# TensorE's loop over the six middle chunks of the attention layer, written out chunk by chunk

## The chip, the core and the metric

The kernel runs on one core of one Trainium2 chip. The metric is the device time of one execution in microseconds (us). Three runs of the kernel before gave 1672.66, 1675.54 and 1678.0 us, so the median is 1675.54 us. The profile shows one further execution, of 1675.7 us; its span from the first to the last instruction is 1673.9 us.

## The reference, cut to what matters

Four graph layers follow each other, each with a residual sum and a layer norm, over 4096 nodes with 128 features. The change lies in the third layer, which is graph attention with four heads of 32 features:

```python
C = alpha_src[None, :, :] + alpha_dst[:, None, :]
adj_t = adj_matrix.T[..., None]
tau = adj_t * jnp.exp(jnp.maximum(0.2 * C, C))
tau_sum = jnp.sum(tau, axis=1, keepdims=True)
att_weights = tau / tau_sum
z = jnp.einsum('mnh,nhf->mhf', adj_t * att_weights, h_prime)
return z.reshape(n, heads * f_out) + bias
```

For every destination node m the layer sums `tau` over all source nodes n (the denominator), and `adj * tau * h_prime` over the same nodes (the numerator). Everything is in fp32.

## The kernel before

The program is written engine by engine: each engine has its own list of instructions, and they meet only at counting semaphores. The layers are called L0 to L3 in the code; L2 is the attention layer. The 4096 destinations of a layer are cut into 8 chunks (`NCH`) of 512 columns, numbered 0 to 7, and the sources into 32 tiles (`NT`) of 128 rows, numbered `nt`.

In one chunk of L2, each tile `nt` goes through four engines. SyncE loads the adjacency in blocks of four tiles into `ring`. VectorE makes `tau` for the four heads, one instruction each (L1298), from rows held in four PSUM banks. GpSimd multiplies `tau` by the adjacency into `tau2`, one instruction for two or three heads at once (L356). ScalarE squares the masked heads and the adjacency (L895, L900, L903). TensorE multiplies twelve times into PSUM: four products for the denominators (`l2_den`, L576 to L578), four for sums that the masked heads need (`l2_low_sums`, L589 to L601) and four for the numerators (`l2_num`, L619). An fp32 product stands in the trace as two weight loads and two matmuls.

`tau` and `tau2` have four slots each (`NTAU`). The last product of a tile raises `l2_mult`, and VectorE, ScalarE and GpSimd wait for it before they write a slot again. So a TensorE that falls back by more than the slots allow stops VectorE, then GpSimd.

A chunk has a tail and a preparation, both run inside the next or the same pass over the tiles. The tail of chunk c runs within chunk c+1: ScalarE takes the sums out of PSUM (`l2_take`, L862 to L865), TensorE transposes and projects them (`l2_tail_low` after tile 2, `l2_tail_numerators` after tile 6, `l2_transpose` after 16, `l2_project` after 18), and VectorE reads the results in PSUM. The preparation spreads the next chunk's destination terms (`l2_spread`, L454, at tiles 21, 23, 25 and 27). Chunk 0 has no tail, chunk 7 no preparation.

All engines run over the chunks in hardware loops, `Fori`. TensorE's code for chunks 0 and 7 is written out and chunks 1 to 6 are a loop (L645); ScalarE's loop is over the same six chunks (L931); VectorE's (L1344) and GpSimd's (L362) are over 1 to 7. In a loop the chunk number is a register, so the semaphore values that TensorE waits for are worked out by register instructions (L574, L588, L596, L638). The three other loops of TensorE are L0's (L450), L1's (L523) and L3's (L674). The order on each engine is the order of the code.

Of the kernel before, what the change touches and what calls it, by code (L numbers as in the profile page):

```python
# [17 lines left out]
NCH = N // CH  # L18
# [59 lines left out]
def gnn_layers_kernel(nc, adjT, adj, x_nat, x_T, wpack, cpack, rpack, out):  # L78
# [5 lines left out]
    with ctx:  # L84
# [297 lines left out]
        def _(pe):  # L382
# [239 lines left out]
            def l2_chunk(c, tail, prepare):  # L622
                for nt in range(NT):
                    l2_den(c, nt, tail)
                    l2_low_sums(c, nt, tail)
                    l2_num(c, nt, tail)
                    if tail and nt == 2:
                        l2_tail_low(c - 1)
                    if tail and nt == 6:
                        l2_tail_numerators(c - 1)  # L630
                    if tail and nt == 16:
                        l2_transpose(c - 1)
                    if tail and nt == 18:
                        l2_project(c - 1)
                    if prepare and nt in (21, 23, 25, 27):
                        if tail and nt == 21:
                            pe.wait_ge(l2_h, c)
                        pe.wait_ge(l2_vnext, (c + 1) * HEADS + (nt - 21) // 2)  # L638
                        l2_spread(c + 1, (nt - 21) // 2, bank[6])
# [2 lines left out]
            pe.wait_ge(l2_consts, 1)  # L642
            pe.wait_ge(s_sel, 1)
            l2_chunk(0, tail=False, prepare=True)
            with pe.Fori(1, NCH - 1) as c:  # L645
                l2_chunk(c, tail=True, prepare=True)
            l2_chunk(NCH - 1, tail=True, prepare=False)
            l2_tail_low(NCH - 1)
# [803 lines left out]
```

## Time and profile before

| what | value |
|---|---|
| median of 3 runs | 1675.54 us (1672.66 to 1678.0) |
| profiled execution | 1675.7 us, span 1673.9 us |
| attention layer, GpSimd's first to last multiplication | 597.67 to 1383.76 us |
| chunks 2 to 6 of it, each | 99.57 to 102.23 us |
| chunk 1 of it | 93.54 us |
| TensorE busy, whole span | 1540.0 us (92%) |
| VectorE, GpSimd busy, whole span | 1487.4 us (89%), 871.9 us (52%) |

The profile lists instructions by engine with their times, the idle time ahead of each, and what ended that idle time, as far as semaphore events tell. A busy share over the whole span mixes four layers that have different limits, so a stretch of one layer has to be looked at by itself. Matmuls overlap in the record, so a high busy share of TensorE is no proof that it works at its peak. The granted clock is a share of TensorE's upper level, 2.4 GHz: 1.00 is that level and 0.50 is 1.2 GHz. A row of a stretch gives its bounds and length in us, then the busy time and, in brackets, the number of instructions of TensorE's matmuls (PE), its weight loads (PEld), VectorE (DVE), ScalarE (ACT) and GpSimd (POOL), then the granted clock, the busy share of the DMA engines and GB/s. A row of a wait names who waited for whom, then us in total, how often, and the longest.

### The profile page before, as it was taken

What the parts mean: (1) busy time and instruction counts of PE and PEld (TensorE: products, weight loads), DVE (VectorE), ACT (ScalarE), POOL (GpSimd) and SP (SyncE); (2) the same over time, 40 slices, a digit from 0 to 9 for tenths busy, and PEclk for the clock granted to TensorE, in tenths of its full rate; (3) what the DMA queues carried; (4) which work ended last, traced back from release to release, by engine and by line L of the source; (5) the groups of instructions that cost most, each with busy time, mean ns of one, the idle gap of its engine ahead of it and who ended that gap; (6) DMA issues with size and microseconds to landing.
All of it is one profiled execution on the core that took longest, in us unless ns stands there. A gap on an engine that the chain in (4) does not pass through costs nothing. (4 is left out here: it accounts for less than half of the span.)

```text
span 1673.9 us, 24852 instructions
## 1 busy us (share of the span) xinstructions
PE 1540.0 (92%) x8502; PEld 584.7 (35%) x8502; DVE 1487.4 (89%) x2080; ACT 1016.8 (61%) x1224; POOL 871.9 (52%) x303
## 2 busy tenths in 40 slices
PE   7999998999999779998998989989899995988887
PEld 3444444444444322322322222232222222433333
DVE  5788888899999789898997979989899998999996
ACT  1000006999999755655555555546556548999995
POOL 0010011111111279999898989989899992111210
PEclk9999999999999879999999999999999997999999
DMA  9778788888888512222221222222122224777661
GB/s 385 249 284 280 275 284 306 312 336 330 323 314 320 209 73 77 102 79 100 76 88 65 101 77 88 89 77 101 68 86 101 86 92 194 277 263 270 263 269 45
DMA packets 43864, 310.32 MB, mean 185 GB/s; under 512 B 4993, under 2 KB 4994, under 8 KB 6658
## 3 DMA queue, kind: packets, MB, share of 16 engines
q1 hardware_dynamic: 39026, 273.91, 44.6%
q10 hardware_dynamic: 4752, 35.13, 5.2%
q8 instruction: 70, 1.15, 0.3%
q14 instruction: 16, 0.13, 0.0%
HBM read 273.37 MB, written 35.65 MB: 185 GB/s over the span
## 5 line engine op out<-in xcount | busy, mean ns | idle before, releaser
L356 POOL TENSOR_TENSOR work<-work,ring 128x1536 f32<-128x1536 f32 (+1 forms) x256 | 745.0, 2946 | 52.2 <-DVE work L1298 52.0
L1298 DVE SCALAR_TENSOR_TENSOR work<-ps,wn,ring 128x512 f32<-128x512 f32 x1024 | 680.4, 742 | 57.5 <-PE ps L619 57.2
L619 PE MATMUL ps<-work,gat 128*32 128x512 f32 x1280 | 274.7, 606 | 13.9 <-POOL work L356 13.9
L589 PE MATMUL ps<-work,gat 128*32 128x512 f32 x512 | 266.6, 603 | 20.1 <-issue 13.3
L576 PE MATMUL ps<-work,en 128*1 128x512 f32 x1024 | 270.1, 600 | 13.3 <-DVE work L1298 13.3
L619 PE MATMUL ps<-work,wp 128*32 128x512 f32 x512 | 267.2, 604 | 0.0
L601 PE MATMUL ps<-ring,wd_a 128*3 128x512 f32 x512 | 266.4, 602 | 0.0
L578 PE MATMUL ps<-work,wd_m 128*3 128x512 f32 x512 | 265.2, 600 | 0.0
L577 PE MATMUL ps<-work,wd_h 128*2 128x512 f32 x512 | 265.2, 600 | 0.0
L666 PE MATMUL ps<-work,xt 128*128 128x512 f32 x512 | 228.6, 601 | 27.2 <-ACT work L953 25.4
L900 ACT ACTIVATE work<-work 128x512 f32<-128x512 f32 x256 | 161.1, 629 | 140.2 <-DVE work L1298 138.9
L405 PE MATMUL ps<-ring,xa 128*128 128x512 f32 x512 | 230.1, 606 | 7.8 <-DMA ring<-in_adjT_dram 7.3
L405 PE MATMUL ps<-ring,xb 128*128 128x512 f32 x512 | 229.2, 599 | 8.4 <-ACT agg L792 8.4
L342 POOL TENSOR_TENSOR xa<-stage,bc 128x512 f32 x8 | 38.3, 4783 | 256.2 <-DVE stage L1065 256.2
L338 POOL COPY xb<-stage 128x512 f32 x8 | 22.3, 2783 | 247.9 <-DVE stage L1065 247.9
L666 PEld LDWEIGHTS ps<-work,xt 128*128 128x128 f32 x512 | 95.7, 191 | 155.4 <-issue 125.4
L405 PEld LDWEIGHTS ps<-ring,xa 128*128 128x128 f32 x512 | 97.5, 194 | 123.6 <-issue 113.8
L1110 DVE TENSOR_TENSOR work<-work,ring 128x2048 f32<-128x2048 f32 x56 | 130.2, 2325 | 10.9 <-DMA ring<-in_adjT_dram 9.6
L405 PEld LDWEIGHTS ps<-ring,xb 128*128 128x128 f32 x512 | 96.3, 192 | 122.8 <-issue 122.6
L370 POOL TENSOR_TENSOR t<-xt,sdg 128x512 f32 (+1 forms) x8 | 21.6, 2698 | 219.8 <-DVE ve L1046 195.4
L593 PE MATMUL ps<-work,attd 128*32 128x512 f32 x256 | 131.0, 593 | 0.0
L619 PE MATMUL ps<-work,t 128*32 128x512 f32 x256 | 130.7, 592 | 0.0
(207 smaller groups left out, 2857.4 us busy)
## 6 DMA issues: line engine op xcount, KB each, us to landing
ring<-in_adjT_dram SPq DMA_DIRECT2D x160, 1024.0 KB, 4.9
ring<-in_adj_dram SPq DMA_DIRECT2D x64, 1024.0 KB, 4.8
s_kept<-work ACTq DMA_DIRECT2D x32, 1024.0 KB, 5.6
work<-s_kept SPq DMA_DIRECT2D x32, 1024.0 KB, 4.8
out_dram<-stage SPq DMA_DIRECT2D x8, 256.0 KB, 5.4
xt<-in_x_T_dram ACTq DMA_DIRECT2D x1, 1536.0 KB, 8.1
xa<-in_x_nat_dram SPq DMA_DIRECT2D x1, 1024.0 KB, 13.5
wp<-in_wpack_dram SPq DMA_DIRECT2D x1, 704.0 KB, 16.1
```

Of the source, the lines that this page charges most:

```text
L356: nc.gpsimd.tensor_tensor(tau2[:, nt % NTAU, 0:k, :], tau[:, nt % NTAU, 0:k, :], a.unsqueeze(1).broadcast_to([P, k, CH]), ALU.mult).then_i ...
L405: last = mm(bank[0], x[:, jt * P:(jt + 1) * P], ring[:, b % RING, t, :], start=(jt == 0), stop=(jt == NT - 1))
L576: mm(bank[5][h * FO:h * FO + 1, :], en[:, nt, h:h + 1], tau[:, slot, h, :], **flags)
L577: mm(bank[5][HALF * FO:HALF * FO + 2, :], wd_h[:, nt, :], tau[:, slot, HALF, :], **flags)
L578: mm(bank[5][MASKED * FO:MASKED * FO + 3, :], wd_m[:, nt, :], tau[:, slot, MASKED, :], start=(nt == 0), stop=False)
L589: mm(bank[7][0:FO, :], g_m, tau2[:, slot, MASKED, :], **flags)
L593: mm(bank[7][2 * FO:3 * FO, :], neg_h[:, nt // 2 * FO:(nt // 2 + 1) * FO], tau2[:, slot, HALF, :], start=False, stop=(nt == NT - 1))
L601: last = mm(bank[5][MASKED * FO:MASKED * FO + 3, :], wd_a[:, nt, :], a, start=False, stop=(nt == NT - 1))
L619: last = mm(bank[4][h * FO:(h + 1) * FO, :], g, tau2[:, slot, h, :], **flags)
L666: last = mm(sum_bank(c), xt[:, jt * P:(jt + 1) * P], inv[:, b, t * CH:(t + 1) * CH], start=(jt == 0), stop=(jt == NT - 1))
L900: fn(tau2[:, slot, MASKED, :], tau[:, slot, MASKED, :], ACT.Square).then_inc(l2_c_sq, 1)
L1298: v.scalar_tensor_tensor(out=tau[:, nt % NTAU, h, :], in0=bank[h], scalar=wn[:, nt, h:h + 1], in1=a, op1=ALU.mult, op0=ALU.is_lt if h == M ...
```

## The change

One line: the hardware loop over chunks 1 to 6 becomes a Python loop, which emits the chunk's code six times.

```diff
             l2_chunk(0, tail=False, prepare=True)
-            with pe.Fori(1, NCH - 1) as c:
+            for c in range(1, NCH - 1):
                 l2_chunk(c, tail=True, prepare=True)
             l2_chunk(NCH - 1, tail=True, prepare=False)
```

The instructions of VectorE, ScalarE, GpSimd and SyncE are the same in both kernels. TensorE's list has 1142 rows of equal instructions before and 2648 now.

At the start of the loop, on TensorE, these rows stand before (`en`, `wd_h` and `wd_m` are the weights of the denominators, `gat` and `wp` those of the sums and numerators, `work` holds `tau` and `tau2`, and `rows` is one of the four buffers of the squared adjacency):

```order
L619 MATMUL ps<-work,wp 32x512
L645 UNCONDITIONAL_BRANCH
L574 ISA
L576 MATMUL ps<-work,en 1x512 x2
L577 MATMUL ps<-work,wd_h 2x512
L578 MATMUL ps<-work,wd_m 3x512
L588 ISA
L589 MATMUL ps<-work,gat 32x512
L596 REGISTER_ALU
L597 MATMUL ps<-rows,gat 32x512
```

At the same place, the end of chunk 0 and the start of chunk 1, these stand now:

```order
L619 MATMUL ps<-work,wp 32x512
L576 MATMUL ps<-work,en 1x512 x2
L577 MATMUL ps<-work,wd_h 2x512
L578 MATMUL ps<-work,wd_m 3x512
L589 MATMUL ps<-work,gat 32x512
L597 MATMUL ps<-rows,gat 32x512
```

The matmuls keep their order, and the branch and the register instructions between them are gone.

At the end of the loop, on TensorE, the last tile's numerators are followed before by the count and the branch back to the loop's first row, and then by chunk 7 (`t` holds weights of the numerators of odd tiles):

```order
L619 MATMUL ps<-work,gat 32x512 x2
L619 MATMUL ps<-work,t 32x512
L619 MATMUL ps<-work,wp 32x512
L645 REGISTER_ALU
L645 COMPARE_AND_BRANCH
L576 MATMUL ps<-work,en 1x512 x2
L577 MATMUL ps<-work,wd_h 2x512
L578 MATMUL ps<-work,wd_m 3x512
```

Now the end of chunk 1 runs on into chunk 2, and so for each chunk up to 7:

```order
L619 MATMUL ps<-work,gat 32x512 x2
L619 MATMUL ps<-work,t 32x512
L619 MATMUL ps<-work,wp 32x512
L576 MATMUL ps<-work,en 1x512 x2
L577 MATMUL ps<-work,wd_h 2x512
L578 MATMUL ps<-work,wd_m 3x512
```

Five branches that were taken (from chunks 1 to 5 back to the loop's start) and one that was not (from chunk 6 on to chunk 7) are no longer there.

## Rows read from the trace of the kernel before

**Rows 1.** The page: busy us and share of each engine.

```profile
PE 1540.0 (92%) x8502; PEld 584.7 (35%) x8502; DVE 1487.4 (89%) x2080; ACT 1016.8 (61%) x1224; POOL 871.9 (52%) x303
```

**Rows 2.** Stretches: chunks 1 to 7, cut at GpSimd's first multiplication of each.

```profile
690.28:783.82 93.54, 92.60 (x812) 28.14 (x808) 89.41 (x149) 55.04 (x100) 92.86 (x34) 1.00 0.26 91
783.82:884.12 100.30, 94.94 (x816) 27.91 (x811) 89.72 (x149) 55.34 (x100) 92.90 (x33) 0.97 0.24 85
884.12:986.26 102.14, 95.20 (x815) 28.06 (x811) 89.73 (x149) 55.35 (x100) 92.91 (x34) 0.97 0.23 84
986.26:1088.49 102.23, 95.37 (x814) 28.09 (x810) 89.73 (x149) 55.33 (x100) 92.91 (x33) 0.97 0.24 84
1088.49:1188.06 99.57, 94.33 (x815) 28.62 (x811) 89.74 (x149) 55.33 (x100) 92.89 (x34) 0.98 0.24 86
1188.06:1287.90 99.84, 93.99 (x816) 27.81 (x812) 89.65 (x149) 55.35 (x100) 92.85 (x34) 0.98 0.25 86
1287.90:1383.76 95.86, 91.49 (x824) 27.27 (x816) 92.64 (x144) 51.42 (x92) 95.02 (x33) 1.00 0.26 89
```

**Rows 3.** Waits of VectorE and GpSimd within chunk 2.

```profile
DVE work L1298 <- PE ps L619: 9.0, 5, 6.2
...
POOL work L356 <- DVE work L1298: 7.4, 5, 3.7
```

**Rows 4.** Waits of GpSimd within chunk 1, then within chunk 7.

```profile
POOL work L356 <- DVE work L1298: 0.7, 2, 0.4
...
POOL work L356 <- DVE work L1298: 0.8, 2, 0.6
```

**Rows 5.** Waits of GpSimd's multiplications for VectorE, whole span.

```profile
POOL work L356 <- DVE work L1298: 52.0, 32, 11.0
```

**Rows 6.** Timeline of TensorE after the first branch: start us, length, idle before.

```profile
787.92 0.60 PE L576 MATMUL ps<-work,en 128*1 128x512 f32 x2 [0.95 <-DVE work L1298]
...
792.43 1.06 PE L589 MATMUL ps<-work,gat 128*32 128x512 f32 x1 [3.47 <-ACT work L903]
```

**Rows 7.** Waits of TensorE's matmuls, whole span, lines L576 and L589.

```profile
PE ps L576 <- DVE work L1298: 13.3, 6, 7.9
PE ps L589 <- issue: 13.3, 3, 4.8
...
PE ps L589 <- ACT work L903: 6.8, 2, 3.5
```

**Rows 8.** Loop branches, ns min/median/max: TensorE in L2, L3, L0; ScalarE in L2.

```profile
L645 PEldq COMPARE_BRANCH  x6: 83/3342/3721, 784.3 to 1288.4; - x6
...
L674 PEldq COMPARE_BRANCH  x7: 76/208/231, 1462.3 to 1657.9; - x7
...
L450 PEldq COMPARE_BRANCH  x6: 83/215/243, 98.1 to 247.7; - x6
...
L931 ACTq COMPARE_BRANCH  x6: 40/45/50, 778.8 to 1282.9; - x6
```

**Rows 9.** Instruction queue's packets, MB: 784.3 to 787.6 us, 788.9 to 792.4, 693 to 784.

```profile
q8 instruction: 1, 0.02, 1.8%
...
q8 instruction: 1, 0.02, 1.7%
...
q8 instruction: 7, 0.11, 0.5%
```

**Rows 10.** Stretches after the first and the fifth branch, and the one from there on.

```profile
790.50:797.20 6.70, 4.77 (x24) 1.69 (x28) 0.97 (x2) 2.21 (x5) 4.83 (x2) 0.50 0.12 48
...
1196.70:1200.00 3.30, 2.83 (x16) 1.15 (x20) 0.00 (x0) 0.00 (x0) 2.86 (x2) 0.50 0.02 7
1200.10:1387.70 187.60, 181.36 (x1604) 55.11 (x1596) 178.32 (x284) 103.77 (x184) 176.37 (x60) 1.00 0.26 87
```

**Rows 11.** Timeline of ScalarE after the first branch: start us, length.

```profile
788.66 0.64 ACT L903 ACTIVATE work<-work 128x512 f32<-128x512 f32 x1
```

**Rows 12.** The chain that ended last, its piece at the layer's end.

```profile
1383.82 1.11 PE ps L619 x8
```

## The prediction

> **What bounds the kernel now.** I read the page first: TensorE is busy for 92% of the span and VectorE for 89%, GpSimd for only 52% [rows 1]. Those are means over four layers, so the next view is the layer that the change touches, cut into its chunks at GpSimd's first multiplication of each [rows 2]. There GpSimd turns out to be the bound: its 32 multiplications take 92.85 to 92.91 us in each of chunks 1 to 6, and chunk 1 as a whole lasts 93.54 us. So chunk 1 has almost no air on GpSimd, and its waits there are 0.7 us [rows 4].
>
> Chunks 2 to 6 do the same work, with the same busy time on GpSimd to 0.1 us, and yet last 99.57 to 102.23 us. Chunk 7 has a tail but no preparation, and its GpSimd waits 0.8 us [rows 4]. Chunk 2 shows where the difference lies: GpSimd waits 7.4 us for VectorE, and VectorE 9.0 us for TensorE's numerators, one of these waits being 6.2 us long [rows 3]. VectorE waits there because the four slots are full: TensorE has not read them. The whole layer agrees: it has 52.0 us of such waits of GpSimd, and the longest, 11.0 us, is the layer's start, when nothing is there to multiply yet [rows 5]; 0.7 is chunk 1 and 0.8 chunk 7 [rows 4], which leaves about 39.5 us in chunks 2 to 6, or 7.9 us each.
>
> Why does TensorE fall back in exactly these five chunks? They are the ones that begin with a branch taken back to the loop's start (L645). The branch takes 3342 ns in the median, 83 ns the one time that it isn't taken, while the branches of TensorE's other loops take about 210 ns [rows 8]. After the first of them TensorE has 0.95 us without a matmul, does the four products of L576 to L578, and then stands still for 3.47 us before L589 [rows 6]. In each of these two pauses one packet of the instruction queue is fetched [rows 9]. The trace puts the second pause down to ScalarE's L903, but that had ended at 789.30 us, 3.1 us before TensorE went on [rows 11, 6], so it is not what was waited for. My reading: the loop's body (some 1620 matmuls and weight loads in a chunk [rows 2]) is longer than what TensorE keeps of its program, so each branch back has to fetch the start of the body again, twice in a row. The other loops of TensorE, with bodies much shorter than this one, don't pay that.
>
> **The pause also costs clock.** After the first and the fifth branch the granted clock is 0.50, the lower level of 1.2 GHz, for 6.7 and 3.3 us, each at one of the long pauses, and from the end of the second of these stretches it is 1.00 for 187.6 us [rows 10]. These stretches add up to 26.6 us over the five branches, 6.6 or 6.7 us three times and 3.3 twice.
>
> **The change part by part.** It removes the loop; the code of chunks 1 to 6 stands one behind the other, and the other engines' code does not change.
>
> (a) The five branches taken go, with both pauses. TensorE's idle time at them, from [rows 7]: the waits of L589 are 13.3 + 6.8 = 20.1 us in five pieces; those of L576 are 13.3 us in six, less 7.9 us for the layer's first, so 5.4 us. Together 25.5 us of standing still, and up to half of the 26.6 us at the lower clock, 13.3 us, on top: at most 38.8 us of TensorE's time. That is a bound from TensorE's side only.
>
> (b) What it is worth is read on GpSimd, the bound of these chunks. They last 100.30 + 102.14 + 102.23 + 99.57 + 99.84 = 504.08 us [rows 2]. Without a branch ahead of them they should last what chunk 1 lasts, 93.54 us, since chunk 1 has the same tail and preparation and is reached without a branch back. I take 93.7 us: chunk 1 follows a chunk that had no tail, while chunk 7 follows one with everything and has 0.1 us more waiting on GpSimd [rows 4]. 5 x 93.7 = 468.5 us, so the gain is 504.08 - 468.5 = 35.6 us. It lies under the 38.8 us of (a) and under the 39.5 us of waits, as it must. The bounds of a chunk: 92.9 us, GpSimd's own work without a wait, which gives 39.6 us; and 95.86 us, chunk 7 to the end of its last multiplication, which gives 24.8 us.
>
> (c) The register instructions that work out semaphore values go too, two or three to a tile. I take 0 for them: chunk 1 has them and chunk 7 has none, and GpSimd waits the same in both to 0.1 us [rows 4]. Their cover is GpSimd's 92.9 us a chunk; if that got shorter, they might show.
>
> (d) Added: five more copies of the body have to be fetched. The loop fetches its body anew in each pass anyway. In chunk 1, passed straight through, seven packets arrive in 91 us [rows 9], and GpSimd waits 0.7 us in all [rows 4]. I take 0; the first rival is the other end.
>
> (e) Late next, once the pauses are gone, is GpSimd itself, busy 92.9 of 93.7 us; VectorE follows with 89.4 to 89.7 us [rows 2]. Behind the layer nothing catches up: the chain to the end of the kernel starts from the last products of chunk 7 [rows 12], and what lies behind it moves forward as a whole.
>
> The sum against the profiled execution: 1675.7 - 35.6 = 1640.1 us. The median of the runs is 1675.54 us, 0.2 us less, so the prediction is 1640 us.
>
> **The rivals.** First, straight code is not free: each new packet of instructions could hold TensorE up, since no block of the copies has been run before. At the branches two packets cost 25.5 us in five places, so about 2.5 us of idle time each. With seven packets a chunk, 35 in the five chunks, that would be 35 x 2.5 = 88 us more, less the 35.6 us: 1728 us. It decides against the change from 1.0 us a packet. Against it stand chunks 1 and 7, which also run blocks for the first time and show no such wait [rows 4]. 3%.
>
> Second, ScalarE's loop goes back at the same five places, and the long pause could be its doing, as the trace names L903. Then only the short wait of L576 goes, 5.4 us [rows 7], and the time is 1670.3 us. Against it: ScalarE's branch takes 45 ns [rows 8], and L903 was done in time. 3%.
>
> Third, TensorE still holds the body's start when it branches, no fetch is needed, and the pause is something at a chunk's start that written-out code has too. The gain is 0 and the time 1675.7 us. Against it: chunks 1 and 7 start without the pause, and a packet arrives in each pause [rows 9]. 2%. The Trainium skill's page "Runtime: NRT & Kernel Launch", section "Instruction fetch mechanics", speaks for this rival in one figure, room for 2048 instructions on TensorE, which would hold this body; in the same section it speaks of a window of two blocks of 256, which would not, and of a stall where a taken branch leaves it. The trace's packets go with the two blocks. The page "Advanced Engine Details and Errata", section "Sequencer and Instruction Queues", gives about 108 ns for a compare-and-branch; by that price five branches would be worth 0.5 us and the time would be 1675.2 us, but the row of L645 has 3342 ns.
>
> Fourth, L3's loop now stands elsewhere in TensorE's list, and its start could fall out of what is kept. Its six branches back would then cost what L645's do, 25.5 / 5 = 5.1 us each, at most 31 us: down to a gain of 5 us, 1671 us, if L3 hid none of it; with half hidden, 1655 us. Against it: the loops of L0 and L3 stand at two different places now, and neither pays [rows 8]. 5%.
>
> **How the numbers follow.** The forecast has 87%. Its ends are the bounds of (b), 1675.54 - 39.6 = 1636 and 1675.54 - 24.8 = 1651 us, widened by what the three runs differ from their median, 2.9 us down, and by 1 us up, since the upper bound charges every chunk with chunk 7's end: 1633 to 1652 us. About one part in twenty of the forecast may still fall outside, so it holds some 82%, and the rivals are left out. A measurement of this kernel can tell about 0.3% from no change, which is 5 us. Faster by more than that: the forecast, the fourth rival and half of the second, 93%. Within it: the third and half of the second, with a little of the rest, 4%. Slower: the first, 3%.
>
> **What would show it.** In the changed kernel's stretches chunks 2 to 6 should each last 93.5 to 94 us and GpSimd should wait under 1 us in each; the granted clock should stay at 1.00 from chunk 1 to the layer's end; no matmul of L589 should wait more than 1 us; L3 should look as it does now. Wrong would be: a new idle time of TensorE about every 14 us (first rival), the 3 to 5 us wait still at each chunk's start (second, third), or branches of L674 above 1 us (fourth).

## The result, and the profile after

The changed kernel takes 1637.17 us (median of 4 runs, 1635.29 to 1638.72) against 1674.1 us before (4 runs in the same comparison): a ratio of 0.9776, 95% interval 0.9754 to 0.9797, or 36.9 us less. The prediction was 1640 us, from 1633 to 1652.

First the span in three parts: up to GpSimd's first multiplication of the attention layer, the layer, and what follows. Columns are those of [rows 2]. The kernel before:

```profile
0.00:597.67 597.67, 553.67 (x1506) 261.92 (x1510) 506.82 (x653) 324.24 (x283) 80.31 (x31) 0.97 0.79 296
597.67:1383.76 786.09, 746.68 (x6416) 217.99 (x6416) 717.50 (x1162) 434.29 (x779) 744.95 (x256) 0.98 0.24 85
1383.76:1673.90 290.14, 239.64 (x584) 104.82 (x584) 263.11 (x267) 258.25 (x162) 46.65 (x17) 0.95 0.60 228
```

The changed kernel:

```profile
0.00:591.60 591.60, 547.70 (x1506) 259.44 (x1510) 506.81 (x653) 324.15 (x283) 80.29 (x32) 0.98 0.82 299
591.60:1342.45 750.85, 737.24 (x6416) 218.55 (x6416) 717.11 (x1162) 432.87 (x779) 744.69 (x256) 1.00 0.26 89
1342.45:1633.50 291.05, 241.66 (x584) 106.46 (x584) 262.94 (x267) 258.37 (x162) 46.62 (x16) 0.94 0.59 227
```

The layer is 35.2 us shorter, with the same work on every engine (GpSimd 744.95 and 744.69 us). The 6.1 us in the first part are not counted as the change's: the code up to there is the same, and in the profiles of experiments one to four, which leave it alone too, the layer starts between 594.6 and 596.9 us. Most of the 6.1 us is there by the first branch of L0's loop (98.1 us before, 93.5 now); why it varies stays open. So the two profiled executions differ by 40.4 us, more than the medians do. The part behind the layer is as long as before to 0.9 us.

Now the chunks, as [rows 2] shows them of before, here 1 to 7 of the changed kernel:

```profile
684.19:777.77 93.58, 92.64 (x812) 28.15 (x808) 89.45 (x149) 55.05 (x100) 92.93 (x33) 1.00 0.26 91
777.77:871.53 93.76, 92.82 (x816) 28.20 (x812) 89.63 (x149) 55.07 (x100) 92.83 (x34) 1.00 0.26 91
871.53:965.30 93.77, 92.84 (x816) 28.21 (x812) 89.65 (x149) 55.05 (x100) 92.86 (x33) 1.00 0.26 91
965.30:1059.04 93.74, 92.80 (x814) 28.18 (x810) 89.62 (x149) 55.06 (x100) 92.82 (x33) 1.00 0.26 91
1059.04:1152.81 93.77, 92.84 (x815) 28.22 (x810) 89.64 (x149) 55.06 (x100) 92.86 (x33) 1.00 0.26 91
1152.81:1246.60 93.79, 92.84 (x816) 28.22 (x812) 89.66 (x149) 55.04 (x100) 92.89 (x33) 1.00 0.26 90
1246.60:1342.45 95.85, 91.49 (x824) 27.26 (x816) 92.64 (x144) 51.41 (x92) 94.92 (x33) 1.00 0.26 89
```

Chunks 2 to 6 last 93.74 to 93.79 us each, in sum 468.8 us where [rows 2] had 504.1. GpSimd is busy for 92.8 to 92.9 us of each, so it is the bound, with 0.9 us of waits left. Chunks 1 and 7, which had no branch back ahead of them, are what they were.

The waits of GpSimd's multiplications for VectorE, whole span, which answer to [rows 5]:

```profile
POOL work L356 <- DVE work L1298: 17.0, 15, 11.0
```

They fell from 52.0 to 17.0 us, and 11.0 us of the rest is the layer's start. On TensorE only the layer's first wait of L576 is left of [rows 7], and none of L589:

```profile
PE ps L576 <- DVE work L1298: 7.9, 1, 7.9
```

The granted clock, third from the right, over one stretch that holds all but the layer's first 6 us; it answers to [rows 10]:

```profile
597.30:1344.50 747.20, 732.82 (x6402) 217.97 (x6394) 713.46 (x1154) 430.81 (x776) 738.99 (x255) 1.00 0.26 90
```

A mean of 1.00 over 747 us could hide a short fall. The rows of the chunks above can't: each has 1.00, where one stretch of 3.3 us at the lower level made 0.98 of a chunk in [rows 2].

The chunk's code is fetched without being waited for. In chunk 2 six packets of the instruction queue arrive, where the kernel before had nine in each of its chunks 2 to 6, and over the whole span the page has 56 where the kernel before had 70, though the program is longer: some three packets at each branch back are no longer fetched. The view of the DMA queues in chunk 2 of the changed kernel (packets, MB, share):

```profile
q8 instruction: 6, 0.10, 0.4%
```

and the page's row for the whole span:

```profile
q8 instruction: 56, 0.92, 0.2%
```

### The profile page after: what moved, and what is told of

The parts are those of the page before. It is cut to its first block and busy times, and to the rows that moved or that the text cites. A ratio compares the mean times of both kernels' runs of the same rounds, so it can differ in the third digit from the quotient of the medians.

```text
span 1633.5 us, 24335 instructions
## 1 busy us (share of the span) xinstructions
PE 1526.6 (93%) x8502; PEld 584.4 (36%) x8502; DVE 1486.9 (91%) x2080; ACT 1015.4 (62%) x1224; POOL 871.6 (53%) x303
## 5 line engine op out<-in xcount | busy, mean ns | idle before, releaser
L576 PE MATMUL ps<-work,en 128*1 128x512 f32 x1024 | 273.2, 594 | 7.9 <-DVE work L1298 7.9
L619 PE MATMUL ps<-work,wp 128*32 128x512 f32 x512 | 263.2, 596 | 0.0
L601 PE MATMUL ps<-ring,wd_a 128*3 128x512 f32 x512 | 262.3, 594 | 0.0
L589 PE MATMUL ps<-work,gat 128*32 128x512 f32 x512 | 262.3, 594 | 0.0
L405 PE MATMUL ps<-ring,xa 128*128 128x512 f32 x512 | 226.2, 597 | 7.8 <-DMA ring<-in_adjT_dram 7.3
```

Of the source, the lines that this page charges most:

```text
L405: last = mm(bank[0], x[:, jt * P:(jt + 1) * P], ring[:, b % RING, t, :], start=(jt == 0), stop=(jt == NT - 1))
L576: mm(bank[5][h * FO:h * FO + 1, :], en[:, nt, h:h + 1], tau[:, slot, h, :], **flags)
L589: mm(bank[7][0:FO, :], g_m, tau2[:, slot, MASKED, :], **flags)
L601: last = mm(bank[5][MASKED * FO:MASKED * FO + 3, :], wd_a[:, nt, :], a, start=False, stop=(nt == NT - 1))
L619: last = mm(bank[4][h * FO:(h + 1) * FO, :], g, tau2[:, slot, h, :], **flags)
```

## The experiments

The theory under test, F: a branch back of TensorE costs when the start of its body is no longer held, so that it has to be fetched again; everything else in these chunks (registers, tails, ScalarE's own loop) is innocent. The rivals are ScalarE's loop (A), which went back at the same five places, and the register instructions (R), which left the program together with the branches.

**One: two chunks in a pass, two branches in place of five.**

```diff
-            with pe.Fori(1, NCH - 1) as c:
-                l2_chunk(c, tail=True, prepare=True)
+            with pe.Fori(0, 3) as i:
+                for k in range(2):
+                    l2_chunk(1 + 2 * i + k, tail=True, prepare=True)
```

> TensorE's loop over chunks 1 to 6 is kept, but a pass holds two chunks, so two branches back are taken in place of five. Theory F (each taken branch back to a body that is no longer held costs two fetches, and 5.9 to 8.5 us of chunk time): two chunks of 99.5 to 102.3 us (chunks 3 and 5), the other middle chunks 93.5 to 94 us, 1649 to 1654 us. Rival A (ScalarE's own loop, which still goes back five times, makes the long pause): five long chunks, 1670 to 1674 us. Rival R (the register instructions that work out semaphore values slow TensorE): five long chunks, about 1674 us.

Measured: 1652.54 us (1650.93 to 1654.21), ratio to the kernel before 0.987 (0.984 to 0.990). Chunks 1 to 6:

```profile
687.72:781.25 93.53, 92.58 (x809) 28.08 (x805) 89.41 (x149) 55.05 (x100) 92.84 (x33) 1.00 0.26 91
781.25:875.01 93.76, 92.81 (x812) 28.22 (x808) 89.64 (x149) 55.07 (x100) 92.83 (x33) 1.00 0.26 91
875.01:977.09 102.08, 95.35 (x814) 28.12 (x810) 89.75 (x149) 55.35 (x100) 93.05 (x33) 0.97 0.24 84
977.09:1070.86 93.77, 92.84 (x814) 28.23 (x810) 89.66 (x149) 55.05 (x100) 92.89 (x33) 1.00 0.25 91
1070.86:1172.41 101.55, 94.60 (x815) 27.89 (x811) 89.75 (x149) 55.37 (x100) 92.93 (x33) 0.97 0.23 84
1172.41:1266.19 93.78, 92.84 (x816) 28.21 (x812) 89.66 (x149) 55.06 (x100) 92.89 (x34) 1.00 0.25 91
```

Exactly the two chunks that begin with a branch back, 3 and 5, are long, and have the lower mean clock. Chunks 2, 4 and 6 have the same register instructions and the same ScalarE loop going back ahead of them, and are short: 93.76 to 93.78 us, as in the changed kernel, which has no register instructions there. A and R both wanted five long chunks, so this run speaks against both. That the register instructions are there is read from the trace, here for one of their lines in chunk 4:

```profile
L596 PEldq ALU_OP  x16: 32/32/32, 980.7 to 1067.1; - x16
```

**Two: three chunks in a pass, one branch.** The same edit with `pe.Fori(0, 2)`, `range(3)` and `1 + 3 * i + k`.

> A pass of TensorE's loop holds three chunks, so one branch back is taken, ahead of chunk 4. Theory F: chunk 4 alone is long, 99.5 to 102.3 us, 1643 to 1646 us. Rivals A and R: five long chunks, 1670 to 1674 us.

Measured: 1645.89 us (1643.62 to 1647.29), ratio 0.9826 (0.9796 to 0.9856). The waits of GpSimd's multiplications for VectorE are 24.3 us, 7.3 us over the changed kernel's, and the added ones fall in the one chunk behind the branch: chunk 4 has 8.1 us of them, the other middle chunks 0.9 each. It lasts 101.09 us, the chunks beside it 93.74 and 93.72. The waits over the whole span, then chunk 4:

```profile
POOL work L356 <- DVE work L1299: 24.3, 18, 11.0
...
970.58:1071.67 101.09, 94.48 (x816) 27.88 (x812) 89.72 (x149) 55.34 (x100) 92.95 (x33) 0.97 0.24 84
```

**Three: six loops of one pass each.** A branch a chunk stays, which is never taken. The register instructions were meant to stay too.

```diff
-            with pe.Fori(1, NCH - 1) as c:
-                l2_chunk(c, tail=True, prepare=True)
+            for k in range(1, NCH - 1):
+                with pe.Fori(k, k + 1) as c:
+                    l2_chunk(c, tail=True, prepare=True)
```

> Each of TensorE's chunks 1 to 6 is a hardware loop of its own with a single pass: the register instructions and one branch a chunk are still there, but no branch back is taken. Theory F: all middle chunks 93.5 to 94.2 us, 1635 to 1642 us. Rival R: five or six long chunks, about 1674 us. Rival A: says nothing of this kernel, except that with ScalarE's loop in place chunks 2 to 6 should stay long, 1660 to 1674 us.

Measured: 1638.28 us (1637.19 to 1640.15), ratio 0.9789 (0.9759 to 0.9818), the changed kernel's time to 1.1 us. The branches (ns min/median/max) and GpSimd's waits:

```profile
L646 PEldq COMPARE_BRANCH  x6: 67/67/76, 781.4 to 1250.2; - x6
```

```profile
POOL work L356 <- DVE work L1299: 17.0, 15, 11.0
```

So a branch that isn't taken costs nothing that can be measured here. Of R this run says nothing, against what was expected of it: its trace has no register instruction at L596, where the kernel before and the first experiment have 96, and none at L574 or L588 either. R is out by the first experiment, where chunks with all their register instructions and no branch back ahead of them are as short as in the changed kernel.

**Four: ScalarE's loop written out, TensorE's kept.**

```diff
-            with act.Fori(1, NCH - 1) as c:
-                o.enter(c, 1, 2)
+            for c in range(1, NCH - 1):
                 l2_chunk(c, tail=True, prepare=True)
-            o.leave(NCH - 2)
```

> The kernel before with ScalarE's loop over chunks 1 to 6 written out, TensorE's loop kept. Theory F: no change, 1672 to 1677 us, TensorE's five branches still 3.3 to 3.7 us. Rival A: the long pause at L589 goes, at least 15 us of the 35 us with it, 1640 to 1660 us. Rival R: no change.

Measured: 1676.52 us (1671.05 to 1679.64), ratio 1.0008 (0.9993 to 1.0024). TensorE's branches, and its waits at L589:

```profile
L645 PEldq COMPARE_BRANCH  x6: 83/3581/3812, 782.4 to 1288.5; - x6
```

```profile
PE ps L589 <- issue: 18.1, 4, 4.8
```

Nothing moved. A is out, and with it the trace's own word for the second pause, ScalarE's L903 in [rows 6]: here four of the five pauses are put down to "issue", which stands for nothing that the profile shows.

In order of branches taken, the times are 1673.59 us with five (the kernel before beside these runs), 1652.54 with two, 1645.89 with one and 1638.28 with none: 7.1, 7.1 and 7.6 us a branch over the last.

**Five and six: how long may a body be?** The prediction took it that TensorE keeps two packets of 256 instructions. Here the changed kernel's other loops of TensorE got longer passes. For L0, with three chunks a pass:

```diff
-            with pe.Fori(2, NCH) as c:
-                l0_chunk(c, tail=True)
+            with pe.Fori(0, 2) as i:
+                for k in range(3):
+                    l0_chunk(2 + 3 * i + k, tail=True)
```

> The changed kernel with longer passes in TensorE's other loops: L0's holds three chunks (528 instructions), L1's two (424), L3's two (288; chunk 1 written out). It asks from which length of a body the branch back has to fetch. Theory F with room for two packets of 256 instructions: L0's one taken branch takes 2 us or more and fetches, L1's and L3's stay at 0.2 us unless the body lies across three packets. If TensorE holds 2048 instructions: all stay at 0.2 us. The time as a whole: 1635 to 1645 us, since one or two pauses of 4 to 6 us in L0 are the most.

> The same with L0's pass of two chunks (352 instructions), L1's of three (636) and L3's of three (432; chunk 1 written out). Theory F with room for two packets of 256: L1's one taken branch takes 2 us or more and fetches, L0's stays at 0.2 us unless its body lies across three packets, L3's, at 432, is likelier than not to lie across three and would then pay too. If TensorE holds 2048 instructions: all stay at 0.2 us. The time as a whole: 1635 to 1648 us.

Measured: 1639.62 us (ratio 0.9786, 0.9769 to 0.9802) and 1638.97 us (0.9787, 0.9771 to 0.9803), as the changed kernel. The sizes here and below are planned ones: the chunks of a pass times the 176, 212 or 144 instructions of TensorE that one pass of L0, L1 or L3 has in the trace, plus two for each added product. In the traces of these runs the bodies have up to 6 fewer. The branches of L0, L1 and L3 (ns min/median/max; the smallest is the one that isn't taken), first with bodies of 528, 424 and 288 instructions:

```profile
L450 PEldq COMPARE_BRANCH  x2: 83/160/238, 157.1 to 246.8; - x2
...
L524 PEldq COMPARE_BRANCH  x3: 76/215/226, 402.2 to 556.7; - x3
...
L677 PEldq COMPARE_BRANCH  x3: 76/208/208, 1492.5 to 1622.6; - x3
```

then with 352, 636 and 432:

```profile
L450 PEldq COMPARE_BRANCH  x3: 83/220/238, 125.5 to 245.1; - x3
...
L524 PEldq COMPARE_BRANCH  x2: 83/152/221, 438.5 to 554.5; - x2
...
L677 PEldq COMPARE_BRANCH  x2: 83/149/215, 1522.3 to 1619.6; - x2
```

None is dear. The expectation of two packets was wrong for 528 and 636, and most likely for 432 too: TensorE keeps more than that.

**Seven to nine: longer bodies, padded.** L0's and L3's loops, three chunks a pass, get one-column products that nobody reads at the end of the body, for example:

```diff
                 for k in range(3):
                     l3_chunk(2 + 3 * i + k, tail=True)
+                for k in range(317):
+                    mm(bank[1][:, 0:1], ident[:, :], ones[:, 0:1], start=True, stop=True)
```

> The changed kernel with two padded loops on TensorE, each passed twice and so branching back once: L0's body of three chunks with 118 one-column products that nobody reads (528 + 472 = 1000 instructions), L3's of three chunks with 217 of them (432 + 868 = 1300). Only the branch rows and the instruction packets count here; the time grows by the added products. If TensorE keeps four packets of 256 instructions, L3's branch pays 2 us or more and fetches, and L0's likely does too. If it keeps eight packets, less one or two that are fetched ahead, both stay at 0.2 us.

> The same with longer padding: L0's body has 168 of the products (1200 instructions), L3's 267 (1500). If TensorE keeps four packets of 256, both branches pay 2 us or more. If it keeps eight, less one or two that are fetched ahead, L0's stays at 0.2 us and L3's, at 1500, is at the edge: the loop of the attention layer, 1706 instructions, pays.

> The padding again, longer: L0's body has 268 of the added products (1600 instructions), L3's 317 (1700, the length of the attention layer's body, 1706). If the length of the body is what made the attention layer's branch fetch, L3's branch pays 2 us or more and fetches, though it stands in another layer; L0's is at the edge. If the attention layer's branch was dear for another reason (the register work of its body, its place in the program), both stay at 0.2 us.

Their times (1917, 1994 and 2126 us) are those of the padding and say nothing. The branches of L0 and L3, with bodies of 1000 and 1300 instructions:

```profile
L450 PEldq COMPARE_BRANCH  x2: 83/160/238, 208.2 to 349.1; - x2
...
L678 PEldq COMPARE_BRANCH  x2: 83/147/211, 1718.7 to 1903.3; - x2
```

with 1200 and 1500:

```profile
L450 PEldq COMPARE_BRANCH  x2: 83/160/238, 226.5 to 385.5; - x2
...
L678 PEldq COMPARE_BRANCH  x2: 83/149/215, 1773.8 to 1979.6; - x2
```

with 1600 and 1700:

```profile
L450 PEldq COMPARE_BRANCH  x2: 83/166/248, 270.5 to 472.0; - x2
...
L678 PEldq COMPARE_BRANCH  x2: 83/1948/3812, 1883.0 to 2112.5; - x2
```

Up to 1600 none is dear, so room for four packets of 256, the other size that the expectations named, is out too. The body of 1700 pays 3812 ns, and the instruction queue brings three packets within 10 us of it, where L0's taken branch in the same run and L3's in the run before have none:

```profile
q8 instruction: 3, 0.05, 2.2%
```

That settles it: a loop in another layer, with other work and no tail, has the attention layer's dear branch as soon as its body is as long as the attention layer's. L3's own loop was still cheap at 1500. The limit lies between 1600 and 1700 instructions (1594 and 1696 as the trace counts them), for bodies that lie in the program as these do. How it depends on where a body begins was not tried.

**Ten: TensorE's other three loops written out too.** In the changed kernel, the loops of L0, L1 and L3 become Python loops.

> The changed kernel with TensorE's other three loops, over L0's, L1's and L3's chunks, written out too. Theory F: their branches back cost 0.2 us each and fetch nothing, 16 of them 3.3 us at most, and most of that is hidden: 1634 to 1639 us, no difference that can be told from the changed kernel. If any taken branch back cost a pause that the branch's own row doesn't show, as much as in L2: 16 times 5 us or more, 1560 us or so.

Measured: 1638.49 us (1633.32 to 1640.54), ratio 0.9777 (0.9755 to 0.9800). No difference from the changed kernel's 1637.17 us: a branch that finds its target costs 0.2 us, and that is hidden. No version of these runs is faster than the changed kernel by more than the measurement can tell.

## Why the prediction was right, and where it was not

**The bound, and the chunk that was taken as the model.** The sum rested on one step: chunks 2 to 6 become like chunk 1, plus up to 0.2 us, so 93.7 us each. They became 93.74 to 93.79 us. The gain in the layer was forecast at 35.6 us and is 35.2. The medians differ by 36.9 us; the 1.3 us beyond the forecast are less than what the first part of the program varies by from run to run, 2.3 us among the four profiles named above alone.

**Why 35 us and not 25.** Part (a) found 25.5 us of idle TensorE and up to 13.3 us from the lower clock, and only as a bound. Measured against the changed kernel's chunks, the five chunks lost 504.1 - 468.8 = 35.3 us, so what came on top of the idle time is 9.8 us, or 2.0 us a branch. The first experiment, with two branches, gives the same by itself. Its waits of TensorE's matmuls:

```profile
PE ps L576 <- DVE work L1299: 10.3, 3, 7.9
PE ps L589 <- issue: 9.4, 2, 4.8
```

Less the layer's first wait, that is 2.4 + 9.4 = 11.8 us of idle time, and its two chunks lost 8.3 + 7.8 = 16.1 us against their neighbours: 2.2 us a branch on top. That these 2 us are the lower clock fits the granted clock of these chunks, 0.97 against 1.00, but the clock was not varied by itself, so it is argued, not shown. The chunks of the kernel before differ among themselves, which bears on it. Chunk 2 stood idle for 0.95 + 3.47 = 4.4 us [rows 6], had the lower clock for 6.7 us [rows 10] and lost 6.5 us against the changed kernel. Chunk 6, behind the fifth branch, had it for 3.3 us [rows 10], stood idle for 4.9 us and lost 6.1:

```profile
1192.20 0.60 PE L576 MATMUL ps<-work,en 128*1 128x512 f32 x2 [0.96 <-DVE work L1298]
...
1197.17 1.06 PE L589 MATMUL ps<-work,gat 128*32 128x512 f32 x1 [3.93 <-issue]
```

So 2.1 us came on top with the longer stretch at the lower clock, and 1.2 with the shorter. That speaks for the clock. Both are less than half of the stretch (3.4 and 1.7 us), which is the most that part (a) allowed.

**Register instructions (c): 0.** Right; chunks 2, 4 and 6 of the first experiment keep them and last what they do in the changed kernel.

**The fetch of straight code (d): 0.** Right. The first rival, a stop at each new packet, would have shown as waits of TensorE in every chunk; L576 and L589 have none there, and the chunks are at 93.8 us. The second rival, ScalarE's loop, fell with the fourth experiment. The third, a pause that written-out code has too, fell with the result itself.

**The reading of the branch.** That a body longer than what TensorE keeps is fetched again was right, and is shown by the padded loops. The size was wrong. The text sided with a window of two packets of 256 and said that the trace's packets go with it; that was more than [rows 9] could tell, since two packets after a branch say how much was fetched, not how much had been kept. Bodies of 528 to 1600 instructions are kept. The figure that the prediction set against the change, room for 2048 instructions in the Trainium skill's page "Runtime: NRT & Kernel Launch", section "Instruction fetch mechanics", is the nearer of the two that this section gives, but the loop of 1706 is not kept all the same. The forecast did not hang on it, as chunks 1 and 7 already showed what a chunk costs without the branch.

**The fourth rival**, that L3's loop would fall out of what is kept, could not have come true for that reason: its body of 144 instructions is far from the limit. Its branches take 0.2 us in the changed kernel:

```profile
L674 PEldq COMPARE_BRANCH  x7: 76/208/211, 1421.9 to 1617.5; - x7
```

## What to carry to other kernels

Look at the first pass of a hardware loop beside the later ones: if the later ones are longer with the same busy times, the branch back is the suspect, and its own row in the trace tells (0.2 us or over 3 us). Then count the body's instructions; here bodies of up to 1600 on TensorE went back at no cost that was seen, and the attention layer's, of 1706, cost some 7 us each time. Write out the long loop only, since straight code was fetched in time and the short loops gained nothing from it.

## What the runs showed of the hardware that was not expected

TensorE kept loop bodies of up to 1594 instructions and not those of 1696 and 1706, as the traces count them, where the prediction had supposed some 512. A taken branch of TensorE that finds its target took 207 to 256 ns in these traces, one that isn't taken 67 to 83 ns, one whose target has to be fetched 3.3 to 3.8 us. In the attention layer a second stop of 3.4 to 4.8 us follows, with another packet fetched in it; behind the padded loop's branch it is 1.85 us. The profile names no releaser for that second stop, or the wrong one (L903); the packets of the instruction queue are what gives it away.
